# Global attention by pairs of heads: scores on 32-row groups, value products of four heads on column groups, ScalarE evicting all transposes

## The diff under test

The loop runs over 32 units of two heads. `g_q` is no longer padded: scores of two heads are two matmuls over 32 rows each, on different row groups, into two banks. `g_s` has two rows of two buffers, `g_pt` a buffer for each of four heads. ScalarE evicts every transpose group; VectorE makes the two mask rows of the next unit before `update`. Value products of all four heads of a tile run in one go (`attend`), heads innermost, each on its own 32 output partitions. Ahead of the loop: no memset of `g_q`, relu by VectorE, queries evicted by ScalarE in one piece, the hidden products of four chunks stacked on 32 partitions each, the key and query chunks interleaved with them, value evictions moved behind the first mask rows on VectorE. SP issues eleven constant DMAs instead of eight (the column of W2 four times).

```diff
-        def s_bank(k):
+        def s_bank(k, e):
+            return (A, S)[k % 2][:, e * 512:e * 512 + 512]
...
-            pool.memset(g_q, 0.0).then_inc(g_zero, 1)
             layer_norm_rstd(1)
...
+            for g in range(4):
+                dve.wait_ge(g_qin_sb, g + 1)
+                dve.tensor_scalar(g_relu[:, g * 512:(g + 1) * 512], g_in[:, g * 512:(g + 1) * 512], 0.0, None, ALU.max)\
+                   .then_inc(g_relu_sb, 1)
+            for g in range(2):
+                keys_and_values(g)
...
+            def mask_rows(n):
+                t, keys = n // 2, L - n // 2 * P
+                for e in range(2):
+                    h = n % 2 * 2 + e
+                    dve.tensor_scalar(g_mask[e][:, 0:keys], g_dist[:, 0:keys], g_thr[:, t, h:h + 1], -BIG,
+                                      ALU.is_gt, ALU.mult).then_inc(g_msk, 1)
+
+            def masked_scores(n):
+                b = n % 2
+                dve.wait_ge(g_msk, 2 * n + 2)
                 if n >= 2:
-                    dve.wait_ge(g_tps, tgroups[n - 2][-1][0] + 1)
+                    dve.wait_ge(g_tps, g_groups[n - 2][-1][0] + 1)
+                for k, c, w in g_chunks[n]:
+                    for e in range(2):
+                        cols = slice(c * 512, c * 512 + w)
+                        dve.wait_ge(g_sps, 2 * k + e + 1)
+                        dve.tensor_tensor_reduce(g_s[b][e][:, cols], s_bank(k, e)[:, 0:w], g_mask[e][:, cols],
...
-                        dve.tensor_copy(g_pt[n % 2][:, c * 512:c * 512 + w], T[gidx % 2][:, 0:w]).then_inc(g_pt_dve, 1)
...
             def update(t):
                 dve.wait_ge(g_ops2, t + 1)
-                dve.wait_ge(g_exp, GH * (t + 1))
                 b = t % 2
                 dve.reciprocal(g_rs[:, GH * b:GH * b + GH], g_sum[:, GH * b:GH * b + GH]).then_inc(g_rsd, 1)
...
+            mask_rows(0)
+            for g in range(4):
+                values(g)
+            for n in range(G_UNITS + 4):
+                if n < G_UNITS:
+                    masked_scores(n)
+                if n + 1 < G_UNITS:
+                    mask_rows(n + 1)
+                if n >= 4 and n % 2 == 0:
+                    update((n - 4) // 2)
...
+            for n in range(G_UNITS + 2):
+                if n >= 3 and n % 2 == 1:
+                    t = (n - 3) // 2
+                    act.wait_ge(g_ops, t + 1)
                     wait(act, g_ops2, t)
                     act.activation(g_ot, H[0][:, 0:P], ACT.Copy).then_inc(g_otsb, 1)
...
+                if 1 <= n <= G_UNITS:
+                    t, pair = (n - 1) // 2, (n - 1) % 2
+                    wait(act, g_ops, t)
+                    for gidx, e, c, w in g_groups[n - 1]:
+                        act.wait_ge(g_tps, gidx + 1)
+                        act.activation(g_pt[2 * pair + e][:, c * 512:c * 512 + w], T[gidx % 2][:, 0:w], ACT.Copy)\
+                           .then_inc(g_pt_sb, 1)
+                if n < G_UNITS:
+                    t = n // 2
                     act.wait_ge(g_nmx, n + 1)
                     if t >= 2:
                         act.wait_ge(g_rsd, t - 1)
...
+                    for e in range(2):
+                        h = n % 2 * 2 + e
+                        row = g_s[n % 2][e][:, 0:L - t * P]
+                        act.activation(row, row, ACT.Exp, bias=g_nm[:, n % 2, e:e + 1],
...
+            def scores(n, chunk):
+                k, c, w = chunk
+                t = n // 2
+                wait(pe, g_smx, 2 * (k - 1))
+                for e in range(2):
+                    h = n % 2 * 2 + e
+                    r = slice(h * GD, (h + 1) * GD)
+                    pe.matmul(s_bank(k, e)[:, 0:w], g_q[r, t * P:(t + 1) * P],
+                              g_k[r, t * P + c * 512:t * P + c * 512 + w], start=True, stop=True).then_inc(g_sps, 1)
+
+            def transpose_group(n, group):
+                gidx, e, c, w = group
+                pe.wait_ge(g_exp, 2 * n + e + 1)
+                wait(pe, g_pt_sb, gidx - 1)
...
+            def attend(t):
+                pe.wait_ge(g_pt_sb, g_groups[2 * t + 1][-1][0] + 1)
+                pe.wait_ge(g_zc, 1)
+                wait(pe, g_otsb, t)
+                for k in range(TILES - t):
+                    for h in range(GH):
+                        c = slice(h * GD, (h + 1) * GD)
+                        last = pe.matmul(H[0][c, 0:P], g_v[:, t + k, c], g_pt[h][:, k * P:(k + 1) * P],
+                                         start=(k == 0), stop=(k == TILES - t - 1), skip_group_check=True)
+                last.then_inc(g_ops, 1)
+
+            for n in range(G_UNITS + 4):
...
+                for i in range(max(len(chunks), (len(groups) + 1) // 2, 1)):
+                    if i < len(chunks):
+                        scores(n, chunks[i])
+                    if i == 0 and n >= 3 and n % 2 == 1 and (n - 3) // 2 < TILES:
+                        attend((n - 3) // 2)
+                    if i == 0 and n >= 4 and n % 2 == 0:
+                        t = (n - 4) // 2
+                        pe.wait_ge(g_otsb, t + 1)
+                        wait(pe, g_upd, t)
+                        pe.transpose(H[1][:, 0:P], g_ot, ident[:]).then_inc(g_ops2, 1)
+                    for group in groups[2 * i:2 * i + 2]:
+                        transpose_group(n - 1, group)
```

More of the change, by code:

```diff
@@ L214, in build @@
         g_ot = carve(P)
[L217 to L221, removed]
+        G_UNITS = TILES * GH // 2
+        g_chunks, g_groups = [], []
+        for n in range(G_UNITS):
+            keys = L - n // 2 * P
+            widths = [min(512, keys - c) for c in range(0, keys, 512)]
+            first = len(g_chunks) and g_chunks[-1][-1][0] + 1
+            g_chunks.append([(first + c, c, w) for c, w in enumerate(widths)])
+            first = len(g_groups) and g_groups[-1][-1][0] + 1
+            g_groups.append([(first + e * len(widths) + c, e, c, w) for e in range(2) for c, w in enumerate(widths)])
         def ln_out(n):
-            return g_mask if n == 1 else ln_scratch
+            return g_mask[0] if n == 1 else ln_scratch
         A = ctx.enter_context(nc.psum_tensor("ps_a", [P, 1024], F32))
@@ L645, in _ @@
[L645 to L648, removed]
+            dve.tensor_reduce(g_w2, ident[:].rearrange("p (g k) -> p g k", g=GH), AX, ALU.add).then_inc(g_w2_done, 1)
+            dve.wait_ge(g_w2_done, 1)
+            dve.tensor_scalar(g_w2, g_w2, g_w[:, 4 * D + LEARNED:4 * D + LEARNED + 1], None, ALU.mult)\
+               .then_inc(g_w2_done, 1)
@@ L691, in evacuate @@
[L691 to L697, removed]
[L698 removed]
+            keys_and_values(3)
+            def mask_rows(n):
[4 more added lines that the diff above has]
+                                      ALU.is_gt, ALU.mult).then_inc(g_msk, 1)
@@ L1124, in _ @@
-                wait(pe, g_hsb, g - 1)
-                pe.matmul(A[0:LEARNED, (g % 2) * 512:(g % 2) * 512 + 512], g_w[:, 4 * D:4 * D + LEARNED],
-                          g_relu[:, g * 512:(g + 1) * 512], start=True, stop=True).then_inc(g_hps, 1)
-            pe.wait_ge(g_hsb, 4)
-            pe.wait_ge(g_v_sb, 4)
-            for t in range(TILES):
-                last = pe.matmul(H[0][:, t:t + 1], g_h[0:LEARNED, t * P:(t + 1) * P],
-                                 g_w[0:LEARNED, 4 * D + LEARNED:4 * D + LEARNED + 1], start=True, stop=True)
@@ new lines, in _ @@
+                last = pe.matmul(H[1][g * LEARNED:(g + 1) * LEARNED, :], g_w[:, 4 * D:4 * D + LEARNED],
+                                 g_relu[:, g * 512:(g + 1) * 512], start=True, stop=True)
+            last.then_inc(g_hps, 1)
+            queries_keys(2)
+            pe.wait_ge(g_hsb, 1)
+            pe.wait_ge(g_w2_done, 2)
+            for k in range(4):
+                last = pe.matmul(H[0][:, k * GH:(k + 1) * GH], g_h[:, k * P:(k + 1) * P], g_w2, start=True, stop=True)
+            last.then_inc(g_zps, 1)
@@ new lines, in _ @@
+            for n in range(G_UNITS + 4):
+                chunks = g_chunks[n] if n < G_UNITS else []
+                groups = g_groups[n - 1] if 1 <= n <= G_UNITS else []
+                for i in range(max(len(chunks), (len(groups) + 1) // 2, 1)):
[10 more added lines that the diff above has]
+                        transpose_group(n - 1, group)
```

239 lines of the change are left out of this document (75 added, 164 removed).

## The program it belongs to

```python
x = x + 0.5 * ffn_stack(layernorm(x))
x = x + attn(layernorm(x))
x = x + 0.5 * ffn_stack(layernorm(x))
# attn, G = 4 heads of dh = 32, Ls = 2048
q_in = x @ Wq.T
q, k, v = split(q_in @ Wqkv.T + bqkv)
scores = einsum('blgd,bmgd->bglm', q, k) / sqrt(Ls)
dx = sigmoid((relu(q_in) @ Wop.T) @ W2.T + b2) * Ls
masked = where(win_mask > dx + windows, -1e18, scores)   # win_mask: 1e18 for earlier keys, else the distance
attn = softmax(masked + scores)
out = einsum('bglm,bmgd->blgd', attn, v)
```

## Baseline

| | us |
|---|---|
| median of 3 runs (3847.8 to 3848.5) | 3847.91 |
| the profiled execution | 3848.15 |
| its span | 3846.4 |
| busy in the span: PE, DVE, ACT, POOL | 3455.1, 3085.4, 2349.1, 2917.2 |
| first score of the global attention starts | 1828.80 |
| its last update ends | 2152.08 |

### One profiled run, no edit

How to read it: one execution, slowest core, us unless ns; L and a number is a source line. 1 busy time by engine, 2 the same in 40 slices (tenths; PEclk the granted TensorE clock), 3 DMA queues, 4 the chain that set the end, 5 groups by cost and what they waited for, 6 DMA issues and landing times. The chain is left out here.

```text
span 3846.4 us, 100641 instructions
## 1 busy us (share of the span) xinstructions
PE 3455.1 (90%) x40888; PEld 2309.6 (60%) x40888; DVE 3085.4 (80%) x5682; ACT 2349.1 (61%) x3523; POOL 2917.2 (76%) x1934
## 2 busy tenths in 40 slices
PE   3699999999999999996999689999999999999997
PEld 3466666666666666663777356666666666666664
DVE  2588888888888888883666588888888888888885
ACT  1466666666676676662333356666677666666663
POOL 0699989999999899971000399989999989899992
PEclk8799999999999999997999799999999999999998
DMA  5100000000000000001000000000000000000000
GB/s 180 64 2 2 2 29 2 29 2 2 29 2 2 29 2 2 2 2 70 1 1 1 1 2 2 2 29 2 2 29 2 2 29 2 29 2 2 2 2 12
DMA packets 31648, 58.66 MB, mean 15 GB/s; under 512 B 11350, under 2 KB 23766, under 8 KB 27350
## 3 DMA queue, kind: packets, MB, share of 16 engines
q1 hardware_dynamic: 31190, 52.23, 4.0%
HBM read 42.79 MB, written 9.44 MB: 14 GB/s over the span
## 5 line engine op out<-in xcount | busy, mean ns | idle before, releaser
L395 POOL TENSOR_TENSOR arena<-arena 128x512 f32<-128x512 f32 x768 | 960.4, 1273 | 146.3 <-ACT arena L746 91.2
L404 POOL TENSOR_TENSOR arena<-arena 128x1024 f32<-128x1024 f32 x384 | 907.6, 2364 | 30.1
L411 POOL TENSOR_TENSOR arena<-arena 128x1024 f32<-128x1024 f32 x384 | 723.0, 1904 | 207.1 <-DVE arena L512 207.0
L958 PE MATMUL ps_a<-w_qk,stream 128*128 128x512 f32 x1536 | 752.1, 613 | 30.9 <-DVE arena L522 27.2
L975 PE MATMUL ps_h<-arena,w_vo 128*128 128x256 f32 x3072 | 732.3, 381 | 0.0
L522 DVE TENSOR_TENSOR arena<-ps_a,arena 128x1024 f32<-128x1024 f32 x384 | 465.1, 1211 | 296.5 <-POOL arena L382 171.5
L975 PEld LDWEIGHTS ps_h<-arena,w_vo 128*128 128x128 f32 x3072 | 564.3, 191 | 66.6
L951 PEld LDWEIGHTS ps_t<-ident,arena 128*128 128x128 f32 x3072 | 355.8, 143 | 354.2 <-POOL arena L411 241.7
L951 PE MATMUL ps_t<-ident,arena 128*128 128x128 f32 x3072 | 410.5, 277 | 116.3 <-POOL arena L411 116.3
L528 DVE TENSOR_REDUCE arena<-arena 128x16 f32<-128x1024 f32 x384 | 455.6, 1208 | 3.2 <-ACT arena L794 0.2
L805 ACT ACTIVATE arena<-ps_a 128x1024 f32<-128x1024 f32 x192 | 196.6, 1024 | 422.0 <-PE ps_t L969 422.0
(11 more groups left out here) (143 smaller groups left out, 6078.2 us busy)
## 6 DMA issues: line engine op xcount, KB each, us to landing
w_qk<-fWqkv SPq DMA_DIRECT2D x12, 1024.0 KB, 4.9
w_vo<-vo_scr SPq DMA_DIRECT2D x10, 1024.0 KB, 7.4
vo_scr<-arena SPq DMA_DIRECT2D x4, 1024.0 KB, 4.0
w<-w_scr SPq DMA_DIRECT2D x10, 341.0 KB, 8.7
arena<-fWqkv SPq DMA_DIRECT2D x6, 512.0 KB, 7.3
arena<-fWo SPq DMA_DIRECT2D x6, 512.0 KB, 8.2
w<-fW SPq DMA_DIRECT2D x12, 192.0 KB, 5.7
rope<-c_rope SPq DMA_DIRECT2D x1, 2048.0 KB
```

Of the source, the lines that this page charges most:

```text
L395: last = pool.tensor_tensor(dst[:, :, h, :], src[:, :, 1 - h, :], tab[:, h:h + 1, :].to_broadcast([P, HEADS, DH // 2]), ALU.mult)
L404: pool.tensor_tensor(r, r, swapped, ALU.add).then_inc(add_s, 1)
L411: pool.tensor_tensor(r, r, rn[st.par(LP)][:, n * HEADS:(n + 1) * HEADS].unsqueeze(2) .to_broadcast([P, HEADS, DH]), ALU.mult).then_inc(rot ...
L958: last = pe.matmul(A[:, n * 512:(n + 1) * 512], stream[:, c0:c0 + P], w_qk[:, st.layer(LP) % 2, off:off + 512], start=True, stop=True)
```

## Forecast, written ahead of the run

TensorE, with no idle time, bounds the kernel. Loop: 101 + 76.7 (Exp) + 4.3 (output copies) + 3 + 20 + 6.2 + 3.9 + 2 = 217; 3848.15 - 106 - 10.4 = 3731 us, range 3708 to 3795.

## Measured

The edit saved 2.7% of the run time.

The kernel after takes 3745.98 us (median of four runs, 3737.9 to 3749.8) against 3848.2 for the kernel before on the same chip: a ratio of 0.9729, interval 0.9715 to 0.9743. The forecast was 3731 us, with a range of 3708 to 3795. The profiled execution took 3746.39 us, 101.8 less than that of before.

What follows compares the result with a forecast made beforehand.

Steps and rivals of the forecast that it cites:

- The groups overlap: TensorE in the loop: two heads' scores cost what one costs; value passes on four column groups take 29 us.
- Form changes at 0.2 us: TensorE in the loop: each switch of tile form costs 0.2 us, 35 us more in all.
- Rival (1): Form changes in the loop cost the upper end, 0.4 us each: 3753 us; chance 0.10.
- Another engine's chain sets the pace: Loop: TensorE needs only 180 us in all, so ScalarE is the busiest of the chain, over 70%.
- The round: Loop: form change, score chunk, form change and two groups of transposes on TensorE, 2.11 us.
- TensorE idle under a tenth of the loop: Sign in the loop that would show the forecast wrong.
- Phases, 101 us: Loop: transposes, score chunks and ScalarE's evictions between Exps, interpolated over key tiles, twice for each of 16 tiles: 101 us.
- The reciprocal, 20 us: Loop: in 14 of 16 tiles Exp waits for two mask rows and a reciprocal on VectorE, about 20 us.
- The clock, rival (3): Half the loop at 1.2 GHz gives 3792 us, all of it 3852; chance 0.12, whole-loop case 0.02 of it.
- the rule on transposes: Trainium skill's rule for TensorE: a transpose does not count as activity for the clock in the same way.
- Ahead of the loop, 10.4 us: Prologue without GpSimd's memset and with reordered projections: first score 10.4 us earlier, bounds 4 to 14.
- Rivals (2) and (4): (2) 128-row column groups overlap by two or not: 3760 or 3818, chance 0.10; (4) nothing overlaps: 3853 or 3871, 0.06.

Runs made afterwards that it cites:

- kernel with full rows: The change with each score multiplied over all 128 rows (summing four heads) instead of 32; 3742.70 us.
- combined kernel: The change plus unused extra score products in first and many later chunks, reciprocal ahead of mask rows, values evicted before first mask rows; 3723.04 us, ratio 0.9666.
- full rows at equal clock: The combined kernel without its extra products and with each head's scores over all 128 rows; 3742.88 us, ratio 0.9722.
- extra products: The change plus two unused score products beside each pair in the first units, on the other two row groups; 3730.14 us.
- reordered reciprocal: The change with VectorE's update issued ahead of the next unit's two mask rows; 3744.83 us, ratio 0.9722.

## Review

### Why the prediction was right, and where its sum was not

It held because its two main terms held. Two others and the clock were wrong in directions that partly cancel; that the sum comes within 15 us is in part luck.

- **The groups overlap: right.** Value passes at 0.028 us (forecast 3.4 us for 128; 3.63 measured in the kernel with full rows at 2.4 GHz). A pair of scores takes 1.06 us, of which 0.86 is what one head's chunk took before.
- **Form changes at 0.2 us: right.** 1.06 less 0.86 is 0.20 on one way, 1.02 less 0.86 is 0.16 on the other. Rival (1) falls.
- **"Another engine's chain sets the pace": wrong.** TensorE is busy 215.64 us of the loop's 232.10, and 157 of 170 in the combined kernel, where the clock is up. ScalarE was to be the busiest; it is busy 92.68 of the 115 us from 1933 on, TensorE 107.28. And TensorE's added work shows: 21 of some 29 us with full rows at equal clock. The round was right (2.11 forecast, 2.08 measured at full clock), but it is a round of TensorE, and this is why the clock costs what it costs: pairs at 16 tiles came 16.4 and 15.9 us apart instead of 10 to 12, and 11.7 and 10.4 with the extra products. "TensorE idle under a tenth of the loop" was named as a sign of being wrong; it came, and the groups overlapped all the same, so it was no such sign.
- **Phases, 101 us: too small.** The term is ScalarE's evictions and their waits for transposes: 78.6 + 49.4 = 128 in the change, 77.6 + 37.2 = 115 with the clock up. So 14 short by the working, and 13 more in the change, where the clock falls.
- **The reciprocal, 20 us: too large.** The wait came as forecast, but 8 times and for 8.4 us, and taking it away gave nothing at equal clock with full rows (217.8 and 217.8) and 0.8 us with packed ones (163.9 and 163.1): TensorE's rounds have to be done anyway.
- **The clock, rival (3): it came true in part.** About 69 of 232 us ran at 1.2 GHz, and its sign came, a granted clock below 0.9 in the loop (0.85). With the clock up the span is 22.6 us shorter (the reordered reciprocal, worth nothing at equal clock, included). The forecast had 2 us, at the start. The rival's place was wrong as well: it looked for the low clock in ScalarE's waits, while the longest stretch is TensorE at work with hardly a gap. Rows 8, a rise after mostly transposes, were taken as proof that this mix keeps the clock up, and they are not: between the two groups of transposes there stand four products of the full array (the row of before under this list). So the trace of before does not disagree with the rule on transposes that the prediction names beside this rival; it leaves the rule open. The price was about right: 61 us for half of the loop's work, which by that sum would spend 169 us at the low clock, is 0.36 for each of them; 22.6 for 69 is 0.33.
- **Ahead of the loop, 10.4 us: right**, 34.3 us from norm to first score as forecast, with the root at once behind the aggregate. That the value evictions queue behind the mask rows cost the 2.6 us that the combined kernel takes back.

TensorE's timeline of before, the row between the two of the earlier trace rows:

```profile
2212.10 3.78 PE L958 MATMUL ps_a<-w_qk,stream 128*128 128x512 f32 x4 [1.89 <-DVE arena L522]
```

Put together for the loop: 217 forecast, + 12 (the span with the clock up and no reciprocal: 196.8 for 101 + 76.7 + 4.3 + 3 = 185), - 20 (reciprocal), + 22.6 - 2 (clock), + 2.7 (first score to first Exp 8.9 instead of 6.2), - 0.2 (end) = 232.1; measured 232.1. The terms are differences between kernels, so this is bookkeeping and no further test. Rivals (2) and (4) fall with the first point; value passes one behind the other, the dearest case of (2), cost 60 us where the heads are outer, against 87 forecast.

### What to carry to other kernels

Small products that are to overlap have to alternate between groups in the order of issue: the same value passes took 0.100 us each in one order and 0.028 in the other. When packing saves passes on the engine that sets the pace, read the granted clock of the packed stretch, not only its busy time: here TensorE stayed at 1.2 GHz through the first units on half of its rows though it was hardly idle, and unused products on the idle row groups brought 13 us. A wait that shows up in the chain is worth nothing by itself while the bound engine has the same rounds to do; compare two kernels at the same clock before pricing it.

### What the runs showed of the hardware that was not expected

- With transposes and 32-row scores on two row groups in turn, TensorE stayed at 0.50 for 28 us with 27.34 us busy; with the scores on all rows it was at 1.00 with 26.92. Behind the first value products rounds of this kind, on shorter rows, ran at 1.00 for 115 us.
- A score product added on an idle row group costs nothing that shows: a chunk of 512 columns with one of 384 beside it takes 1.07 us in the combined kernel (1872.69 to the transposes at 1873.76), and 1.06 without in the change.
